# The remainder of the expert weights and the block products of the token lists: both on VectorE, none on GpSimd

### What is the reference?

```python
h = x + layer_norm(x, ln1_g, ln1_b) @ attn_w.T
t = layer_norm(h, ln2_g, ln2_b).reshape(-1, 128)
logits = t @ gate_w.T                                  # 4096 x 8
top_vals, top_idx = top_k(logits, 2)
rw = softmax(top_vals)
for e in range(8):
    g, u = t @ gate_proj[e].T, t @ up_proj[e].T        # 128 -> 512 each
    out += comb[:, e:e+1] * ((silu(g) * u) @ down_proj[e].T)
return h + out
```

### Which lines change?

VectorE forms both halves of `gu_lo`, one after the other, and GpSimd none; the semaphore `gu_lo_pool` goes. In each of the 8 chunks VectorE, after the two one-hot tiles, waits for its own `tile_hot` and makes the product with the block numbers; GpSimd's loop of 8 products goes.

```diff
--- before.py
+++ after.py
@@ -255,7 +255,6 @@
         weights_loaded = [sem(f"weights_loaded{i}") for i in range(2)]
         gu_hi_ready = sem("gu_hi_ready")
         gu_lo_ready = sem("gu_lo_ready")
-        gu_lo_pool = sem("gu_lo_pool")
         res_step = sem("res_step")
         res_root = sem("res_root")
         mix_step = sem("mix_step")
@@ -563,16 +562,6 @@
 
             for i, n in enumerate(TAIL_ROOTS):
                 root(n, NB + i)
-            pool.wait_ge(gu_hi_ready, 1)
-            pool.tensor_tensor(gu_lo[:, E // 2:, :], gu_raw[:, E // 2:, :], gu_hi[:, E // 2:, :], ALU.subtract).then_inc(gu_lo_pool, 1)
-
-            for c in range(NCHUNK):
-                pool.wait_ge(hot_ready, c + 1)
-                need(pool, ids_psum, c - HOT_RING + 1)
-                blocks = choice_block[:, c * CHUNK:(c + 1) * CHUNK].unsqueeze(2).to_broadcast([P, CHUNK, NTILE])
-                pool.tensor_tensor(tile_ids[c % HOT_RING][:, :, 0, :], tile_hot[c % HOT_RING][:], blocks, ALU.mult).then_inc(block_ids_ready, 1)
-
-
             pool.wait_ge(zn_stored, 16 * (ITERS - ROW_LAST + 1))
             pool.wait_ge(tail_stored, 32)
             pool.wait_ge(lists_ready, 2)
@@ -783,8 +772,7 @@
                 last.then_inc(ids_psum, 1)
 
             pe.wait_ge(slots_ready, 1)
-            pe.wait_ge(gu_lo_ready, 1)
-            pe.wait_ge(gu_lo_pool, 1)
+            pe.wait_ge(gu_lo_ready, 2)
             pe.wait_ge(weights_loaded[1], 16)
 
             packs = [None]
@@ -1219,7 +1207,8 @@
             normalise(in_zn, acc, slice(MID, NT), next(root_no)).then_inc(norm_done, 1)
 
             dve.wait_ge(gu_hi_ready, 1)
-            dve.tensor_tensor(gu_lo[:, 0:E // 2, :], gu_raw[:, 0:E // 2, :], gu_hi[:, 0:E // 2, :], ALU.subtract).then_inc(gu_lo_ready, 1)
+            for e in (slice(0, E // 2), slice(E // 2, E)):
+                dve.tensor_tensor(gu_lo[:, e, :], gu_raw[:, e, :], gu_hi[:, e, :], ALU.subtract).then_inc(gu_lo_ready, 1)
 
 
             def over_experts(a):
@@ -1291,6 +1280,9 @@
                                   slot_col[:, k, n].unsqueeze(2).to_broadcast([P, CHUNK, P]), ALU.is_equal)
                 dve.tensor_tensor(tile_hot[c % HOT_RING][:], tile_row[:].unsqueeze(1).to_broadcast([P, CHUNK, NTILE]),
                                   slot_tile[:, k, n].unsqueeze(2).to_broadcast([P, CHUNK, NTILE]), ALU.is_equal).then_inc(hot_ready, 1)
+                blocks = choice_block[:, c * CHUNK:(c + 1) * CHUNK].unsqueeze(2).to_broadcast([P, CHUNK, NTILE])
+                dve.wait_ge(hot_ready, c + 1)
+                dve.tensor_tensor(tile_ids[c % HOT_RING][:, :, 0, :], tile_hot[c % HOT_RING][:], blocks, ALU.mult).then_inc(block_ids_ready, 1)
 
             dve.wait_ge(ids_psum, NCHUNK)
             block_id, row_id = ps_ids[:, 0:NTILE], ps_ids[:, NTILE:2 * NTILE]
```

### What does the profiler show before the change?

One profiled execution on the slowest core, in us unless ns is written; L12 is line 12 of the kernel. 1 busy time (PEld: TensorE's weight loads), 2 busy tenths in 40 slices (PEclk: granted clock), 3 DMA queues, 4 the chain that ended last, 5 costly groups with the idle time before them and its releaser, 6 DMA issues.

```text
span 1381.1 us, 24412 instructions
## 1 busy us (share of the span) xinstructions
PE 1242.6 (90%) x6759; PEld 962.5 (70%) x6760; DVE 1093.9 (79%) x2264; ACT 1150.2 (83%) x2029; POOL 319.5 (23%) x307
## 2 busy tenths in 40 slices
PE   2899999999999999999999999999994249999970
PEld 1677777777777777777777777777773238888860
DVE  6788888889988998989988888989897874444338
ACT  5999999999999999999999999999981136666645
POOL 6000000001111111211111111112112466666645
PEclk9999999999999999999999999999997559999995
DMA  4641111131211113111121221111104001111125
GB/s 124 238 169 35 35 36 48 36 95 38 48 37 36 39 38 102 46 38 34 40 44 43 68 65 38 39 51 34 38 23 183 23 12 42 46 46 47 46 63 153
DMA packets 61730, 83.41 MB, mean 60 GB/s; under 512 B 9360, under 2 KB 38160, under 8 KB 61424
## 3 DMA queue, kind: packets, MB, share of 16 engines
q1 hardware_dynamic: 57136, 73.50, 18.6%
q0 software_dynamic: 4544, 9.32, 2.4%
HBM read 61.35 MB, written 20.38 MB: 59 GB/s over the span
## 4 chain that ended last, share of the span: by engine, by line
PE 88%; DVE 8%; ACT 2%; DMA 1%; POOL 1%; issue 1%; SPq 0%; DVEq 0%; ACTq 0%
PE ps_acc L659 55%; PE ps_acc L671 8%; PE ps_s L627 8%; PE ps_s L827 7%; PE ps_acc L815 4%; PE ps_acc L808 2%; DVE stats L1017 1%; DVE acc L1027 1%; DVE tile_hot L1292 1%; DVE z_t L1290 1%; PE ps_acc L835 1%; PE ps_acc L700 1%; DVE work L1238 1%; DMA gu_raw<-back_dram 1%; PE ps_acc L677 0%
## 5 line engine op out<-in xcount | busy, mean ns | idle before, releaser
L919 ACT ACTIVATE e_full<-ps_s 128x1024 f32<-128x1024 f32 x512 | 523.7, 1043 | 35.6 <-PE ps_s L627 35.6
L659 PE MATMUL ps_acc<-e_hi,val_hi 128*128 128x512 f32 x1024 | 431.0, 421 | 0.0
L929 ACT ACTIVATE e_hi<-e_full 128x1024 fp32r<-128x1024 f32 (+1 forms) x512 | 410.4, 870 | 0.0
L659 PE MATMUL ps_acc<-e_lo,val_hi 128*128 128x512 f32 x1024 | 404.2, 395 | 0.0
L659 PE MATMUL ps_acc<-e_hi,val_lo 128*128 128x512 f32 x1024 | 401.0, 392 | 0.0
L1165 DVE TENSOR_TENSOR e_lo<-e_full,e_hi 128x1024 fp32r<-128x1024 f32 x256 | 312.8, 1222 | 62.8 <-ACT e_hi L929 60.9
L1168 DVE TENSOR_TENSOR e_lo<-e_full,e_hi 128x1024 fp32r<-128x1024 f32 x256 | 311.7, 1218 | 0.0
L659 PEld LDWEIGHTS ps_acc<-e_hi,val_hi 128*128 128x128 f32 x1024 | 192.3, 188 | 92.0 <-issue 56.8
L659 PEld LDWEIGHTS ps_acc<-e_hi,val_lo 128*128 128x128 f32 x1024 | 192.9, 188 | 45.3
L659 PEld LDWEIGHTS ps_acc<-e_lo,val_hi 128*128 128x128 f32 x1024 | 193.1, 189 | 31.8
L1163 DVE CAST e_hi<-e_full 128x512 fp32r<-128x512 f32 x256 | 107.2, 419 | 61.2 <-ACT e_full L919 42.3
(11 more groups left out here) (181 smaller groups left out, 1325.6 us busy)
## 6 DMA issues: line engine op xcount, KB each, us to landing
stack_l<-xt_dram SPq DMA_DIRECT2D x128, 128.0 KB
stack_r<-xt_dram SPq DMA_DIRECT2D x256, 64.0 KB
xt_dram<-staged SPq DMA_DIRECT2D x12, 512.0 KB, 6.3
w_head<-w_attn SPq DMA_DIRECT2D x64, 64.0 KB, 1.8
gu_raw<-gu_w SPq DMA_DIRECT2D x1, 4096.0 KB, 12.5
val_hi<-xn_dram SPq DMA_DIRECT2D x6, 512.0 KB, 3.7
val_lo<-xn_dram SPq DMA_DIRECT2D x6, 512.0 KB, 4.7
x_sb<-x SPq DMA_DIRECT2D x4, 512.0 KB, 5.9
```

The costliest lines, as they stand in the source:

```text
L659: last = pe.matmul(ps_acc[j % 2][:, half, :], v[val][:, s, :], e[ring][:, 2 * side + half, :], start=(i == 0 and side == 0 and n == 0), st ...
L919: act.activation(e_full[:, slot % 2, 2 * side:2 * side + 2, :], ps_s[:, 2 * side:2 * side + 2, :], ACT.Exp, scale=SCALE, accum_out=z_sum[j ...
L929: act.activation(e_hi[i % RING][:, units, :], e_full[:, slot % 2, units, :], ACT.Copy).then_inc(hi_act, 1)
```

### What were the times without the change?

| | |
|---|---|
| time, median of 3 runs | 1383.14 us (1383.12 to 1384.13) |
| the profiled execution | 1383.02 us, its span in the trace 1381.1 us |
| TensorE, busy | 1242.6 us (90%) |
| ScalarE, busy | 1150.2 us (83%) |
| VectorE, busy | 1093.9 us (79%) |
| GpSimd, busy | 319.5 us (23%) |

### What was expected?

The prediction took VectorE's chain between attention and experts as the bound, with GpSimd taking turns with it. Its terms, 3.3 + 1.5 = 4.8 us, led from 1383.1 to 1378.3 us, between 1376.5 and 1380.2.

### Faster or slower?

The edit hardly moved the run time (-0.31%).

| | before | after |
|---|---|---|
| time, median of 12 runs | 1383.68 us (1383.10 to 1385.08) | 1379.45 us (1378.62 to 1380.28) |
| the profiled execution, and its span | 1383.02 us, 1381.1 us | 1378.83 us, 1376.2 us |
| VectorE, busy | 1093.9 us | 1091.4 us |
| GpSimd, busy | 319.5 us | 291.1 us |

The ratio is 0.9969, with an interval from 0.9962 to 0.9977: 4.2 us (1383.68 - 1379.45) faster. VectorE has taken over work from GpSimd, and yet its busy time is 2.5 us lower (1093.9 - 1091.4). A busy time that falls when work is added must have held waiting before.

A forecast was written before the change was run, and what follows sets the result against it.

The forecast's parts named there:

- The first term: At the remainder and start of the choice: 6.18 us given back, logits copy 2.8 to 2.9 later, net about 3.3 us earlier.
- The second term: In the eight list chunks: 2.58 us each with the product on VectorE, 20.7 us where 22.2, so 1.5 us more.
- ScalarE's product stays hidden: In the list chunks: ScalarE's product, like TensorE, adds no time beside VectorE's chain; no size of its own.
- the rest shifts earlier whole: After the lists: gathers wait for lists, expert weights are long ready, so all later work moves by the full 4.8 us.
- The way to the other side: At the choice: something other than GpSimd holds the 6.60 us operation, which stays; about 1384.5 us; slower was given 0.02.

### Why was the prediction right, and which of its terms were off?

**The main cause.** In this kernel VectorE's operations with two operands in SBUF and GpSimd's operations, which here all read SBUF, do not overlap: one of the two engines stands still until the other's instruction has ended, and the wait is shown as its busy time. GpSimd's half of the remainder therefore did not run beside VectorE's own; it ran after it, for 8.6 us (13.05 - 4.43). The first 2.35 us of that passed while VectorE was idle, copied the logits out of PSUM and made one reduction; the rest held VectorE's next two-input operation for 6.2 us, 6.60 instead of 0.42. Moving it cost VectorE 2.7 us on the path and gave 6.2 back. Shown by two runs: with the second half alone moved to VectorE, the operation took 0.43 us and the kernel 1380.09 us, against 1383.42 for the kernel before beside these runs; with the half made by nobody and VectorE's program as before, it took 0.42 us and the kernel 1376.87. Cut into eight instructions, GpSimd's half held six two-input operations for 0.5 to 1.1 us each, and no reduction.

The Trainium skill, in "SBUF — State Buffer", section "SBUF: two separate sides", says that VectorE and GpSimd share one pair of SBUF ports as "an exclusive lock, not a bandwidth split", that whoever starts first has it for the whole instruction, and that a VectorE operation with two SBUF inputs needs it against a GpSimd operation that reads SBUF. The trace agrees: 6.60 us for the two-input operation, and 0.42 for the reduction just before it, while the same GpSimd instruction ran.

**The first term, 3.3 us for the remainder, was right in its mechanism and a little small.** It was taken as 6.18 won, less 2.8 to 2.9 of delay of the logits copy. Counted from the start of the weights' rounding, the second step of the choice comes 3.52 us earlier. The logits copy is delayed by 2.67 us on that count (13.06 before, 15.73 after) and not by 2.8 to 2.9: the two halves take 8.76 us together where 8.86 (twice 4.43) was reckoned, and the copy starts 0.08 us before they have ended.

**The second term, 1.5 us for the list products, was right up to 0.1 us.** A chunk took 2.73 us, was put at 2.58, and takes 2.58. From the first start to the end of the last product the eight chunks take 20.72 us, forecast 20.7, where they took 22.2. From the first chunk to the first step that uses the lists it is 22.03 us where it was 23.45, 1.42 less; with the products alone moved, 22.04. The 0.1 us of difference lies behind the last product: the lists are used 1.31 us after its end, where it was 1.22. That ScalarE's product stays hidden is no longer quite so: it takes 0.77 us beside VectorE's 0.75, from the same start, and the matmuls now wait for ScalarE; but it ends only 0.02 us later, and where the rest of the 0.09 comes from is not shown.

**The step that failed in these profiles is that the rest shifts earlier whole.** Counted as above, the first transpose of the expert stage comes 5.02 us earlier, not 4.8, but the last scattered tile only 4.44. In that stage TensorE's granted clock stands at 0.50 (1.2 GHz) when it starts, after a stretch in which TensorE was mostly idle, and rises to 1.00 (2.4 GHz) some us later. The rise comes at a different distance from the start in each of the profiles. In stretches of 2 us from the first transpose, the kernel before (columns: the stretch, its length, TensorE's busy time and matmuls, the granted clock, the DMA engines' busy share and GB/s):

```profile
1134.51:1136.51 2.00, 1.78 (x4) 0.50 0.14 33
1136.51:1138.51 2.00, 2.00 (x7) 0.56 0.25 66
1138.51:1140.51 2.00, 1.64 (x11) 1.00 0.10 33
```

and the kernel after:

```profile
1130.92:1132.92 2.00, 2.00 (x7) 0.50 0.26 68
1132.92:1134.92 2.00, 2.00 (x9) 0.71 0.15 33
1134.92:1136.92 2.00, 1.85 (x11) 1.00 0.13 35
```

The kernel before got the full clock between 4 and 6 us after its first transpose, the kernel after only between 6 and 8. The matmuls show what that costs: the ninth product with the expert weights takes 0.40 us before and 0.63 after. The first and the ninth of these products, before:

```profile
1134.73 0.79 PE L827 MATMUL ps_s<-gu_hi,rows_hi 128*128 x1 [0.34 <-issue]
...
1138.42 0.40 PE L827 MATMUL ps_s<-gu_hi,rows_lo 128*128 x1
```

and after:

```profile
1129.31 0.79 PE L815 MATMUL ps_s<-gu_hi,rows_hi 128*128 x1 [0.50 <-issue]
...
1133.09 0.63 PE L815 MATMUL ps_s<-gu_hi,rows_lo 128*128 x1
```

The first scattered tile follows the first transpose by 14.10 us before and 14.65 after, the last by 206.89 and 207.47: the 0.55 lost at the start are still there 190 us later. Up to 0.17 of them are not the clock's: after, the first of these products starts 2.39 us after the first transpose, before the rise, where it is 2.22 before and 2.22 to 2.25 in the other profiles. The profiles of all six kernels:

| kernel | full clock begins: its share of the stretch of us after the first transpose | first scattered tile, after the first transpose | last scattered tile, after the first transpose |
|---|---|---|---|
| second half made by nobody | 40% of 4 to 6 us | 14.09 us | 206.89 us |
| before | 12% of 4 to 6 us | 14.10 us | 206.89 us |
| half moved alone | 50% of 6 to 8 us | 14.52 us | 207.31 us |
| half in eight pieces | 48% of 6 to 8 us | 14.52 us | 207.31 us |
| after | 42% of 6 to 8 us | 14.65 us | 207.47 us |
| products moved alone | 10% of 6 to 8 us | 14.84 us | 207.67 us |

The percentages are (granted clock - 0.50) / 0.50 of the stretch. Where the rise comes after 6 us, the whole stage runs later, by up to 0.8 us; between the first two rows the rise moves and the stage does not. With the products alone moved to VectorE, 0.8 us of the 1.4 won in the lists went this way in its profile, and 0.7 were left at the last scattered tile, as in the medians. This was read from one profile of each kernel, and no run held the clock fixed, so whether the change itself brings the later rise, or each execution falls as it may, stays open: the spans of the twelve executions after lie between 1376.2 and 1378.5 us, and the profiled one is the shortest. The Trainium skill, in "TensorE: Matmul & The Clock Gate", section "Part 1: The HAM clock gate (the "warmup" mystery)", says that the throttled state is the default and that activity releases it; the 0.50 at the start of the stage agrees.

So the sum was 3.3 + 1.5 = 4.8 us and 1378.3 us; the trace has 3.5 + 1.4 = 4.9 (5.0 at the first transpose), the expert stage takes back 0.6, and the medians differ by 4.2, to 1379.45 us. Of the 1.1 us between that and the forecast, 0.5 is the time of the kernel before, taken as 1383.1 from three runs and 1383.68 in twelve. The way to the other side that was named, a hold that has nothing to do with GpSimd, is refuted by the run without the half.

### What carries over to other kernels?

Splitting an elementwise operation between VectorE and GpSimd gained nothing here, where both halves read two operands from SBUF: GpSimd's half took 8.6 us after VectorE's own (13.05 - 4.43), against 4.3 for VectorE to make it itself (8.76 - 4.43), of which 2.7 were on the path. To find such a case, look in the profile for one operation that takes far longer than its twin of the same shape, and for what ends just before it does: 0.28 us lay between the two here. Such waiting hides inside busy time, so no column of idle time shows it.

### What did the runs show that was not expected?

In the choice GpSimd's pieces and VectorE's two-input operations take turns: VectorE's waiting operation runs, and a next piece then holds the one after it, so that cutting the half up (1381.92 us in one execution) spread the wait without removing most of it: 4.9 us of holds in place of 6.2. And the start of the expert stage came out 0.4 to 0.8 us longer in the profiles in which TensorE's clock rose late, against the 4.2 us that the change won.
